# A GNN kernel on one core: the bases of the cells move into two spare partitions of the one-hot cells

### What does this kernel compute?

```python
x = x * rsqrt(mean(x * x) + EPS) * rms_w @ W_down
src, dst = edge_index                      # 40,000 edges
msg = (x @ Wl)[src] + (x @ Wr)[dst]
e = einsum('ehd,hd->eh', leaky(msg), att)  # scores per edge, then a softmax per dst
```

### What was edited?

The pieces of the bases are loaded into partitions 125 and 126 of `hot` itself, over the zeros there, after the counts are taken; each piece has its own place, so the four loads wait for no product. The rows 125 to 127 of `before`, and so of `within`, are filled with ones, so that one product adds rank, mark and bases. `ones_2`, `base_in` and the second product are gone; one memset on GpSimd gives way to one affine_select.

```diff
@@ prepare_phase
-        ones_2 = sb("ones_2", [2, P], BF16)
-        base_in = sb("base_in", [2, 2, PB, WIDTH], BF16)
-        base_landed = [sem(f"pr_base_landed{k}") for k in range(2)]
+        base_landed = [sem(f"pr_base_landed{k}") for k in range(PIECES)]
@@ block.sync
             for q in range(PIECES):
-                if q >= 2:
-                    eng.wait_ge(ranked, (q - 1) * PC // COLS)
-                eng.dma_start(base_in[:, q % 2, :, 0:COLS * NB], base_tab[:, q * PC:(q + 1) * PC, :]
-                              .rearrange("t (n c) b -> t n (c b)", c=COLS))\
-                   .then_inc(base_landed[q % 2], 16)
+                eng.dma_start(hot[EP:EP + 2, q * PB:(q + 1) * PB, 0:COLS * NB], base_tab[:, q * PC:(q + 1) * PC, :]
+                              .rearrange("t (n c) b -> t n (c b)", c=COLS)).then_inc(base_landed[q], 16)
@@ block.gpsimd
-            eng.memset(ones_2[:, :], 1.0).then_inc(masks, 1)
...
             eng.affine_select(out=before[:, :], in_=ones[:, :], compare_op=ALU.is_gt, fill=0.0, base=0,
-                              pattern=[[1, P]], channel_multiplier=-1).then_inc(masks, 1)
+                              pattern=[[1, P]], channel_multiplier=-1).then_inc(filled, 1)
+            eng.wait_ge(filled, 3)
+            eng.affine_select(out=before[:, :], in_=before[:, :], compare_op=ALU.is_ge, fill=1.0, base=EP - 1,
+                              pattern=[[0, P]], channel_multiplier=-1).then_inc(masks, 1)
@@ block.tensor
             for n in range(EC // COLS):
                 q = n * COLS // PC
                 if n * COLS % PC == 0:
-                    eng.wait_ge(base_landed[q % 2], 16 * (q // 2 + 1))
+                    eng.wait_ge(base_landed[q], 16)
                 if n >= 3:
                     eng.wait_ge(slotted, n - 2)
                 here = ranks[:, (n % 3) * 512:(n % 3) * 512 + COLS * NB]
-                eng.matmul(here, within[:, :], hot[:, n, 0:COLS * NB], start=True, stop=False)
-                eng.matmul(here, ones_2[:, :], base_in[:, q % 2, n % PB, 0:COLS * NB], start=False, stop=True)\
-                   .then_inc(ranked, 1)
+                eng.matmul(here, within[:, :], hot[:, n, 0:COLS * NB], start=True, stop=True).then_inc(ranked, 1)
```

More of the change, by code:

```diff
@@ L271, in _ @@
                               pattern=[[-NT, NT], [0, NT]], channel_multiplier=1).then_inc(filled, 1)
-            eng.wait_ge(filled, 3)
+            eng.wait_ge(filled, 4)
             eng.affine_select(out=same[:, :, :], in_=same[:, :, :], compare_op=ALU.is_ge, fill=0.0, base=NT - 1,
                               pattern=[[NT, NT], [0, NT]], channel_multiplier=-1).then_inc(filled, 1)
-            eng.wait_ge(filled, 4)
+            eng.wait_ge(filled, 5)
             eng.affine_select(out=lower[:, :, :], in_=same[:, :, :], compare_op=ALU.is_gt, fill=0.0, base=0,
@@ L288, in _ @@
             eng.memset(empty[:, :], -BIG).then_inc(empty_ready, 1)
-            eng.wait_ge(filled, 5)
+            eng.wait_ge(filled, 6)
             eng.memset(unused[:, :, 1], NO_DST).then_inc(unused_ready, 1)
@@ L365, in _ @@
         def _(eng):
-            eng.wait_ge(masks, 11)
+            eng.wait_ge(masks, 10)
             for q in range(PIECES):
```

### What did one profiled run look like?

The page is one execution under the profiler, slowest core; times in us unless marked ns, Lnnn a source line. Parts: engine busy times, 40 slices in busy tenths (PEclk is TensorE's granted clock), DMA queues, the critical chain, the costliest instruction groups (busy, mean ns, idle before and its releaser), DMA issues. The chain is left out here.

```text
span 2651.8 us, 35107 instructions
## 1 busy us (share of the span) xinstructions
PE 2177.5 (82%) x11137; PEld 1788.3 (67%) x11138; DVE 1611.2 (61%) x2575; ACT 611.7 (23%) x1237; POOL 768.4 (29%) x761
## 2 busy tenths in 40 slices
PE   5989945888888870067859999999979999996988
PEld 4167735777777770056748888888868878775876
DVE  7699957999999910288755334432246663354257
ACT  0055532222222200033221112210022111224421
POOL 1588813777777767300010000000000000000000
PEclk9999977999999955578879999999989999998999
DMA  1344443222222140544065435632256654431246
GB/s 49 99 131 152 133 13 116 57 61 55 59 57 57 49 164 2 203 177 166 28 218 189 146 121 198 223 146 95 95 207 231 240 200 159 175 124 56 88 179 212
DMA packets 127524, 339.99 MB, mean 128 GB/s; under 512 B 39578, under 2 KB 47437, under 8 KB 126001
## 3 DMA queue, kind: packets, MB, share of 16 engines
q1 hardware_dynamic: 92529, 282.99, 31.5%
q0 software_dynamic: 33440, 52.83, 6.7%
q10 hardware_dynamic: 1440, 2.62, 0.3%
HBM read 231.96 MB, written 106.22 MB: 128 GB/s over the span
## 5 line engine op out<-in xcount | busy, mean ns | idle before, releaser
L1696 PE MATMUL ch_acc<-ch_right_hi_a,ch_left_hi 128*128 128x512 f32 x1520 | 603.4, 397 | 26.9 <-issue 23.7
L1699 PE MATMUL ch_acc<-ch_right_lo_a,ch_left_hi 128*128 128x512 f32 x1520 | 598.0, 393 | 0.0
L784 POOL DMA_INDIRECT s_tab<-sc_score,sc_pair_i x444 | 480.7, 1083 | 188.5 <-issue 134.4
L1696 PEld LDWEIGHTS ch_acc<-ch_right_hi_a,ch_left_hi 128*128 128x128 f32 x1520 | 288.6, 190 | 88.8 <-issue 29.7
L1699 PEld LDWEIGHTS ch_acc<-ch_right_lo_a,ch_left_hi 128*128 128x128 f32 x1520 | 288.5, 190 | 62.0
L1698 PE MATMUL ch_acc<-ch_right_hi_a,ch_left_lo 128*128 128x512 f32 x820 | 321.4, 392 | 0.0
L856 PE MATMUL sc_msgs<-sc_xlr_hi,sc_hot_t 128*128 x888 | 231.9, 299 | 63.7 <-issue 34.3
L297 POOL DMA_INDIRECT edge_tab<-pr_record,pr_slot_i x160 | 202.8, 1267 | 127.1 <-issue 127.1
L804 ACT ACTIVATE sc_hot_w<-sc_hot,sc_weight 128x128 f32<-128x128 f32 x444 | 142.0, 390 | 376.3 <-DVE sc_hot L950 376.3
L856 PEld LDWEIGHTS sc_msgs<-sc_xlr_hi,sc_hot_t 128*128 128x128 f32 x888 | 169.2, 191 | 82.4 <-issue 82.4
L1159 PE MATMUL so_turn<-so_ident,so_prob 128*128 128x128 f32 x400 | 65.2, 336 | 191.5 <-ACT so_prob L1126 137.7
(11 more groups left out here) (279 smaller groups left out, 3578.5 us busy)
## 6 DMA issues: line engine op xcount, KB each, us to landing
sc_rows<-row_tab SPq DMA_DIRECT2D x111, 256.0 KB, 3.3
s_tab<-pr_empty SPq DMA_DIRECT2D x10, 2560.0 KB
so_scores<-s_tab SPq DMA_DIRECT2D x10, 2560.0 KB, 10.7
ch_left_in<-adj_tab SPq DMA_DIRECT2D x40, 640.0 KB, 5.0
x<-ch_y SPq DMA_DIRECT2D x30, 512.0 KB, 3.0
ch_left_in<-x SPq DMA_DIRECT2D x30, 512.0 KB, 4.2
ch_row_in<-x SPq DMA_DIRECT2D x30, 512.0 KB, 5.6
z<-ch_y SPq DMA_DIRECT2D x20, 512.0 KB, 2.6
```

What stands on the lines that cost most here:

```text
L784: eng.indirect_dma_start(s_tab, bass.IndirectOffsetOnAxis(ap=pair_i[:, c:c + 1], axis=0), score[:, c * HEADS:(c + 1) * HEADS], None).then_ ...
L1696: eng.matmul(here, high, right_hi(n)[:, n0:n0 + 512], start=(k == 0), stop=False, skip_group_check=True)
L1699: mm = eng.matmul(here, high, right_lo(n)[:, n0:n0 + 512], start=False, stop=(k == kt - 1), skip_group_check=True)
```

### How long did it take before?

| | before |
|---|---|
| median of 3 runs | 2655.69 us (2654.68 to 2657.39) |
| profiled execution: its own time | 2653.63 us |
| profiled execution: span | 2651.8 us, mean granted clock 0.926 |
| busy in the span | TensorE 2177.5, VectorE 1611.2, ScalarE 611.7, GpSimd 768.4 us |
| rank loop (first product to last maximum) | 68.33 to 136.93 us |
| end of preparing, first DMAs of the score phase | 397.01 us |

### What happened to the run time?

Change in run time: -0.82%.

| | before | after |
|---|---|---|
| median of 4 runs each | 2655.18 us | 2633.11 us (2630.21 to 2635.41) |
| ratio after / before | | 0.9918, 95% interval 0.9903 to 0.9933 |
| profiled execution, span | 2651.8 us | 2632.8 us, mean granted clock 0.922 |
| first maximum of the rank loop | 69.53 us | 68.83 us |
| slots copied for the placing loop | 137.72 us | 110.45 us |

The kernel is faster by 22 us, 0.8%. The rank loop first. This is the timeline of the changed kernel's VectorE over the loop: `x16` rows are the sixteen maxima of one piece, the lines between them make integers of the slots.

A forecast was written before the change was run, and what follows sets the result against it. TensorE's two products were taken to bound the rank loop, then VectorE's maximum: 42.4 us in place of 68.2 and a start 0.5 us sooner, about 26 us. With 25.5 us taken off, it forecast 2630 us, range 2625 to 2638.

The forecast's parts named there:

- What set the pace: Rank loop: TensorE's two products of 0.53 us each make a block 1.06 us; VectorE's maximum waits 0.38 us.
- What took over: Rank loop: with one product a block, VectorE's maximum becomes the limit, one every 0.60 us.
- The sum for preparing: Rank loop: four pieces take 42.4 us in place of 68.2, first maximum 0.5 us sooner; about 26 us less.
- What hung on it: Up to the end of preparing: placing loop, small stores and score phase follow VectorE; GpSimd stays some 8 us ahead.
- The loads: Loads of x and first score-table fills move from 103 to about 67 us, finishing before they are needed.
- The other side: Score phase: a low-clock stretch shifted over its products costs more than 25 us, about 2665 us; slower given 0.02.

### Why was the prediction right, and where it was off?

**What set the pace.** The prediction said that TensorE's two products of 0.53 us set the pace of the rank loop and VectorE waited 0.38 us a block for the second. The second product is the main cause of the outcome: without it a block took 0.585 us and not 1.06, and the loop ended 27.3 us sooner. This was shown: with a product of zeros added back to the changed kernel, and everything else left as changed, a block took 1.06 us again and the time was 0.9996 of the kernel before (0.9972 to 1.0019), where the change gives 0.9918.

**What took over.** It said that VectorE's maximum would become the limit at 0.60 us a block, from two short reductions whose starts stood closer than their duration. It came every 0.585 us, with no wait for TensorE after the first block. Taking the maximum twice moved the end of the slots by 37.55 us, 0.587 us for each of 64 blocks: VectorE has no slack there.

**The sum for preparing.** It was 26 us: four pieces of 16 maxima and a visible 1.0 us of integer steps, 42.4 us in place of 68.2. The trace has 110.45 - 68.83 = 41.6 us in place of 68.2, and a first maximum 0.7 us sooner: 27.3 us. The 0.8 us between the two sums of the loop come mostly from a maximum every 0.585 and not 0.60 us. The score phase began 25.7 us sooner.

**What hung on it.** It said that the placing loop (VectorE's one-hot products for the second half of the edges) and the small stores follow VectorE and that GpSimd's scatters, ahead by 26 us, would stay some 8 us ahead. Their last one ended at 333.3 us against 339.9 us for VectorE, 6.6 us ahead.

**The loads.** It held that the earlier loads bring nothing. With the old waits put back and one product kept, x was loaded 21.9 us later and the placing loop began 0.54 us later; the ratio to the kernel before was 0.9922 (0.9886 to 0.9958), where the change alone gives 0.9918.

**Where it was off.** It took 25.5 us off the whole kernel; the medians differ by 22.07 us. The time, 2633.11 us for a forecast of 2630, lay inside the range. The step that failed is the last one, by which the lead at the end of preparing passes whole to the end of the kernel and the stages on the way keep their lengths. Two terms were left out.

- In the placing loop 2.05 us came back (221.46 to 223.51 us). The shorter rank loop leaves 136 and not 123 of GpSimd's scatters to run beside VectorE there. With all but 8 scatters gone, the placing loop had none beside it and took 207.04 us, 0.12 us less for each scatter taken away; 13 more scatters at that price are 1.6 of the 2.05 us. With a product of zeros added back to the changed kernel 123 scatters were beside the loop again and it took 221.96 us. With the maximum taken twice it was 117 scatters and 222.22 us, no less, so the price holds to about half a microsecond. The Trainium skill, "SBUF — State Buffer", section "SBUF: two separate sides", says that GpSimd and VectorE share a pair of ports under an exclusive lock, where the second to come blocks; of VectorE's instructions it names those in a two-port mode and, against a GpSimd instruction that reads SBUF, those with two inputs in SBUF. The loop agrees in that the one-hots of 444 columns took 536 ns in the mean beside scatters and 445 ns without, while a reduction of 256 columns stayed at 412 and 411 ns. Of the second kind it shows nothing: a sum of two inputs in SBUF took 425 ns with scatters beside the loop and without, ten of them in each. Which port was held no run here shows.
- After preparing, the lead fell from 25.7 to 19.0 us in the two profiled executions, 4.5 us of it in the last stage (the chain of dense products), which took 1319.7 us before and 1324.2 us after with the same 5,560 products. The medians differ by 22.07 us and these two executions by 19.06, so some 3 of the 6.7 us are the scatter between executions. The rest was not settled. Between the kernel with the product of zeros and the one with the old waits, on one chip, the lead went from 24.8 us at the score phase to 28.3 us at the last stage and 22.4 us at the end. The score phase, from its first DMA to the first load of the softmax, took 695.7 to 701.3 us in the five traces that scatter all edges, so some us come and go there as well. In the six traces the last stage took 1324.2, 1324.0 and 1323.9 us where it began at 1308.6, 1313.3 and 1321.3 us, and 1319.7, 1318.1 and 1320.9 us where it began at 1332.1, 1341.6 and 1351.3 us. So a mere delay (the maximum taken twice) went with a shorter stage. In part of that stage the granted clock read 1.00 before and 0.98 after, and there the changed kernel took 120.88 us against 118.12. Each is one profiled execution, the clock as the cause is argued and not shown, and no run separated it.

The two windows of that part, the kernel before and the changed one:

```profile
2204.23:2322.35 118.12, 112.17 (x523) 92.31 (x521) 37.40 (x31) 21.84 (x21) 6.32 (x12) 1.00 0.43 156
```

```profile
2182.50:2303.38 120.88, 113.74 (x523) 93.51 (x521) 37.39 (x31) 21.83 (x21) 6.31 (x12) 0.98 0.43 152
```

**The other side.** The way to a slower kernel that was named, a low-clock stretch moved over the score phase, did not come: the stretch of the score phase with its scatters read a granted clock of 0.88 in both kernels (673.20 and 675.80 us long), and the part of it at half the clock (0.50, the 1.2 GHz level) held the same 201 products, 43.0 us of TensorE's time before and 43.2 after. A small loss of that kind may lie in the last stage, as said.

### What carries over to other kernels?

Where two engines alternate on a ring of buffers, the gain of thinning the slower one is bounded by the other's own pace: read it as start-to-start distance of back-to-back instructions (0.585 us here), not as duration (0.67 us), and add the steps that were hidden in the old wait. Rows of an operand that are zero by padding can carry a second term of the sum for free, if they are filled after the last reader that needs the zeros. Then follow the lead through the later stages by one instruction that both traces have; work of a neighbouring engine that loses its cover (here 13 scatters, some 2 us) takes a part of it back.

### What did the runs show of the hardware that was not expected?

- A product of 500 columns took as long with 2 rows of weights and data as with 128: in the kernel with the product of zeros both start 0.53 us after the one before them.
- A product of 500 bf16 columns took 0.53 us from start to start in the rank loop, although the granted clock read 1.00 (of 2.4 GHz) in the window 71 to 77 us; products of 512 columns in the last stage start some 0.225 us apart (1500.08, 1500.31, 1500.54 us in the trace of the kernel before) at the same reading. The weight loads of that loop, with two products a block, begin only 0.43 us after the one before has ended, those of the last stage run under the products, as these rows of the kernel before show. What holds them back was not tried. As an estimate from these figures: had a product taken 0.23 us, two would have taken 0.46 us, less than VectorE's 0.585, and the change would have had next to nothing to win in this loop.

```profile
1500.08 0.39 PE L1696 MATMUL ch_acc<-ch_right_hi_a,ch_left_hi 128*128 128x512 f32 x1
1500.09 0.19 PEld L1698 LDWEIGHTS ch_acc<-ch_right_hi_a,ch_left_lo 128*128 128x128 f32 x1
1500.31 0.39 PE L1698 MATMUL ch_acc<-ch_right_hi_a,ch_left_lo 128*128 128x512 f32 x1
```

- VectorE's maximum over 500 columns in PSUM lasts 0.67 us by its record, but the next starts 0.585 us after it.
- Beside GpSimd's indirect DMAs three of four groups of VectorE's one-hots were drawn out (445 to 536 ns at 444 columns, 279 to 331 and 341 to 380 ns at 128), while the fourth (341 and 343 ns), the reductions (411 and 412 ns) and the operations with two inputs (425 ns both) were not.
